# Windowed attention beside a routed feed-forward on eight cores: the first q/k products on four x tiles, and the v products spread over the attention units

## The chip, the cores and the metric

The program runs on the 8 cores of one Trainium2 chip. Each core has one of the 8 batch elements (2048 tokens of 1024 features, float32) and all weights; the cores exchange nothing. The metric is the device time of the slowest core, in microseconds (us). "TensorE" is the matrix engine, "VectorE", "ScalarE" and "GpSimd" the other compute engines, and "SyncE" issues most plain transfers.

## The reference

```python
xn = _layernorm(x, axis=-1)
x = x + attention(xn) + ffn(xn)
# attention: 16 heads of 64; windows of 256 queries, each sees its own 256 keys and 128 on either side
dots = einsum(q_window, k_window) * 64 ** -0.5   # masked outside the sequence
out  = softmax(dots) @ v_window @ w_proj.T + b_proj
# ffn: 8 experts, the 2 best of a token, mixed by the softmax of their two logits
act = (xt @ w0.T + b0) * silu(xt @ w1.T + b1)
out = sum over the 2 chosen experts of weight * (act @ w2.T + b2)
```

## The kernel before, in words

A core's tokens lie in 16 tiles of 128. The work has three stages.

**The start.** Every x tile is loaded (`load_x`, SyncE's queue, line 1103), its mean and variance are taken on VectorE (`LS`, line 818), a Newton step on VectorE makes the inverse deviations of up to four tiles at once (`NW`, lines 828 to 841), ScalarE normalizes to bf16 (`LN`, line 1024), SyncE stores the normalized tile to a scratch tensor in HBM for the later gathers (line 1123), TensorE turns it (`XT`, 8 transposes, line 374) and ScalarE copies the turned tile out of PSUM (line 1032). A tile's v is two products of 8 matmuls each, one for each half of the features (`V ti h`, line 384), which VectorE empties with the bias (line 848). q and k are made for chunks of four tiles (512 tokens): `QK c p w` is one product of 8 matmuls for chunk c and head pair p (line 400), q (w = 0) emptied by VectorE (line 858), k (w = 1) by ScalarE (line 1038). Before the attention stand tiles 0 to 7 (loaded, normalized, turned, with v of all eight), `GS` (column sums of the router's weights, line 389) and the 16 products of chunk 0.

**The attention.** 64 units, eight windows by eight head pairs. Unit u has the scores of unit u+1 (`S`, line 478; ScalarE takes the exponential, line 1050), then the unit's fill, then its own weighted sum `AV` (lines 501 and 506), which VectorE divides (lines 968 and 970). The fill is a list by hand, `fill[u]` in `build_order`: router logits (`LG`, `LT`), the second half of the tiles (`LS`, `NW`, `LN`, `XT`, `V`), the q/k products of chunks 1 to 3, the routing (`RT1` to `RT3`, all on VectorE: lines 868 to 906 and `route`, lines 641 to 807), the one-hot products that sort the tokens (`OHB` on VectorE, lines 924 and 926; `OH` on TensorE, line 436), the tables made of them (`TAB`, lines 941 to 953) and the output projection (`PROJ`, lines 448 and 452; added to x in `ob` on VectorE, line 961, stored by SyncE, line 1147, and the next x tile loaded into the same `ob`, line 1109). Window w needs v of tiles 2w-1 to 2w+2.

**The feed-forward.** 39 blocks of 128 sorted tokens go through the gathered expert weights (lines 537 and 561). GpSimd issues its transfers: after `s_tab` (set by `TAB`) three gathers of tokens (line 1182), then the first block's weights (lines 1205 to 1214), which wait for given attention units to be over.

What sets the order: **one list, `ORDER`, for all engines**. Each engine's program walks it and does its own part of each item, in that order, so nothing on an engine overtakes what stands ahead of it. Items that need a PSUM bank take them in turn: `GBANK` gives the items before `EARLY` eight banks, and those behind it two. An item on TensorE first waits (`ghead`) until the item that last had its bank was emptied. SyncE's and GpSimd's programs hold their transfers in program order, each on its own queue: SyncE's is q1 (hardware_dynamic), GpSimd's q0 (software_dynamic). GpSimd's first transfers are the weights wv (two halves, 16 KB float32 rows written as 8 KB bf16 rows), wqk (four parts, each for two head pairs) and b2p; they wait for x tiles 1, 5 and 7 (lines 1161 to 1167). An x tile is 128 rows of 4 KB, a normalized tile 128 rows of 2 KB, each part of wv and wqk 128 rows of 8 KB as written.

```python
EARLY = GUSE[("GS",)]
GBANK = [i % 8 if i < EARLY else i % 2 for i in range(len(GEV))]
def ghead(t, it):
    i = GUSE[it]
    j = GPREV[i]
    if j is not None:
        t.wait_ge(s_gd if GEV[j] == "D" else s_ga, GCNT[j])
    return gbank(it)
```

Of the kernel before, what the change touches and what calls it, by code (L numbers as in the profile page):

```python
# [19 lines left out]
NW = 8  # L20
# [6 lines left out]
KB = 1024  # L27
# [11 lines left out]


def build_order():
    o = [("LS", 0), ("NW", 0, 1), ("LN", 0), ("XT", 0), ("LS", 1), ("LS", 2), ("NW", 1, 2), ("V", 0, 0)]
    o += [("LN", 1), ("LN", 2), ("XT", 1), ("XT", 2), ("LS", 3), ("LS", 4), ("NW", 3, 2), ("LN", 3), ("LN", 4)]
    o += [("V", 1, 0), ("V", 2, 0), ("LS", 5), ("LS", 6), ("V", 0, 1), ("V", 1, 1), ("LS", 7), ("NW", 5, 3)]
    o += [("V", 2, 1), ("XT", 3), ("XT", 4), ("LN", 5), ("LN", 6), ("V", 3, 0), ("V", 4, 0), ("V", 3, 1), ("V", 4, 1)]
    o += [("XT", 5), ("LN", 7), ("XT", 6), ("V", 5, 0), ("XT", 7), ("V", 6, 0), ("V", 5, 1), ("V", 6, 1)]
    o += [("V", 7, 0), ("V", 7, 1), ("GS",)]
    for p in range(NP):
        o += [("QK", 0, p, 0), ("QK", 0, p, 1)]
    fill = {u: [] for u in range(64)}  # L50
    for p in range(8):
        fill[p].append(("LG", p))
        if p:
            fill[p].append(("LT", p - 1))
    for i in range(4):
        fill[2 * i + 1] += [("QK", 1, i, 0), ("QK", 1, i, 1)]
        fill[i] += [("LS", 8 + i)] + ([("NW", 8, 4)] if i == 3 else [])
        fill[3 + i] += [("LN", 8 + i)]
        fill[4 + i] += [("XT", 8 + i)]
        fill[5 + i] += [("LS", 12 + i)]  # L60
    for i in range(4):
        fill[8 + i] += [("QK", 1, 4 + i, 0), ("QK", 1, 4 + i, 1)]
    fill[8] = [("LT", 7)] + fill[8] + [("NW", 12, 4), ("RT1",), ("V", 8, 0)]
    fill[9] += [("RT2",), ("V", 8, 1), ("V", 9, 0)]
    fill[10] += [("V", 9, 1), ("RK",), ("GW", 0)]
    fill[11] += [("GW", 1), ("GW", 2), ("GW", 3), ("V", 10, 0)]
    fill[12] += [("V", 10, 1), ("V", 11, 0)]
    fill[13] += [("V", 11, 1)]
    fill[14] += [("PROJ", 0, 0), ("PROJ", 0, 1)]
    fill[15] += [("PROJ", 1, 0), ("PROJ", 1, 1)]  # L70
    for p in range(8):
        fill[16 + p] += [("QK", 2, p, 0), ("QK", 2, p, 1)]
        fill[32 + p] += [("QK", 3, p, 0), ("QK", 3, p, 1)]
    for i in range(9):
        fill[16 + min(i, 7)] += [("RT3", i)]
    for i in range(4):
        fill[18 + i] += [("LN", 12 + i)]
        fill[19 + i] += [("XT", 12 + i)]
    for i in range(8):
        fill[24 + i] += [("V", 12 + i // 2, i % 2)]  # L80
    for w in (1, 2, 3, 4, 5, 6):
        for i in range(4):
            fill[8 * (w + 1) + 2 * i + 1] += [("PROJ", 2 * w + i // 2, i % 2)]
    fill[24] += [("OHB", 0)]
    fill[25] += [("OH", 0)]
    fill[26] += [("OHB", 1)]
    fill[28] += [("OH", 1)]
    fill[29] += [("OHB", 2)]
    fill[33] += [("OH", 2)]
    fill[34] += [("OHB", 3)]  # L90
    fill[36] += [("OH", 3)]
    fill[37] += [("TAB",)]
    fill[62] += [("BX",)]
    o += [("S", 0, 0), ("S", 0, 1)]
    for u in range(64):
        if u + 1 < 64:
            o += [("S", u + 1, 0), ("S", u + 1, 1)]
        o += fill[u]
        o.append(("AV", u))
    for i in range(4):  # L100
        o.append(("PROJ", 14 + i // 2, i % 2))
    return o


ORDER = build_order()

GUSE = {}
# [4 lines left out]
        on_act = _it[0] in ("XT", "BX") or (_it[0] == "QK" and _it[3] == 1)  # L112
        GEV.append("A" if on_act else "D")

EARLY = GUSE[("GS",)]
GBANK = [i % 8 if i < EARLY else i % 2 for i in range(len(GEV))]
GPREV = [max([j for j in range(i) if GBANK[j] == GBANK[i]], default=None) for i in range(len(GEV))]
GCNT = [sum(1 for x in GEV[:i + 1] if x == GEV[i]) for i in range(len(GEV))]
# [2 lines left out]
def build_program():  # L121
# [23 lines left out]
    def sb(name, shape, dtype, off):  # L145
        return nc.alloc_sbuf_tensor_at(name, shape, dtype, offset=base + off)
# [39 lines left out]
    wqk = [wqk2[p // 2][:, (p % 2) * 2048:(p % 2 + 1) * 2048] for p in range(NP)]  # L186
    wv = [sb(f"wv{h}", [128, 8 * 512], BF16, 32 * KB + h * 8 * KB) for h in range(2)]
    xnT = [sb(f"xnT{i}", [128, 8 * 512], BF16, 48 * KB + i * 8 * KB) for i in range(2)]
    XSO = [64 * KB, 68 * KB, 160 * KB, 164 * KB] + [72 * KB + i * 4 * KB for i in range(4)]
    xs = [sb(f"xs{i}", [128, D], F32, XSO[i]) for i in range(8)]  # L190
    kr = [sb(f"kr{i}", [128, NP * 512], BF16, 72 * KB + i * 8 * KB) for i in range(2)]
    qr = [sb("qr0", [128, NP * 512], BF16, 144 * KB), sb("qr1", [128, NP * 512], BF16, 88 * KB)]
# [8 lines left out]
    xnr = [sb(f"xnr{i}", [128, D], BF16, XNO[i]) for i in range(10)]  # L201
# [70 lines left out]
    def sem(name):  # L272
        return stack.enter_context(nc.semaphore(name))
# [2 lines left out]
    d_cf = sem("d_cf")  # L276
    d_bvb = sem("d_bvb")
    d_x = [sem(f"d_x{i}") for i in range(8)]
    d_xn8 = sem("d_xn8")
    d_xn = [sem(f"d_xn{i}") for i in range(2)]  # L280
    d_xT = [sem(f"d_xT{i}") for i in range(2)]
    d_xres = [sem(f"d_xres{i}") for i in range(4)]
# [13 lines left out]
    s_g = sem("s_g")  # L296
# [47 lines left out]
    def xplace(ti):  # L344
        return ti if ti < 8 else ti % 4
# [264 lines left out]
    def dve_program(v):  # L610
# [201 lines left out]
        for it in ORDER:  # L812
            n = it[0]
            if n == "LS":
                ti = it[1]
# [27 lines left out]
            elif n == "V":  # L843
                ti, h = it[1:]
# [7 lines left out]
                v.tensor_copy(g_sb[:], gbank(it)[:, 0:8]).then_inc(s_gd, 1)  # L852
            elif n == "QK" and it[3] == 0:
                c, p, _w = it[1:]
                if c == 0 and p == 0:
                    v.wait_ge(d_xn8, 16 * 8)
                v.wait_ge(s_g, GUSE[it] + 1)
                v.tensor_scalar(out=qr[c % 2][:, p * 512:(p + 1) * 512], in0=gbank(it)[:], scalar1=bqk[:, p:p + 1],
                                scalar2=None, op0=ALU.add).then_inc(s_gd, 1)
# [3 lines left out]
            elif n == "LT":  # L863
                j = it[1]
# [46 lines left out]
            elif n == "GW":  # L911
                j = it[1]
# [42 lines left out]
            elif n == "PROJ":  # L955
                ti, h = it[1:]
# [144 lines left out]
    def sp_program(q):  # L1101
        def load_x(ti):
            q.dma_start(out=xs[xplace(ti)][:], in_=x_in[ti * 128:(ti + 1) * 128, :]).then_inc(d_x[xplace(ti)], 16)

        def load_xT(j):
            q.dma_start(out=xTc[j % 2][:], in_=xTc_in[j * 128:(j + 1) * 128, :]).then_inc(d_xT[j % 2], 16)

        def load_res(ti):
            q.dma_start(out=ob[OBI[ti]][:], in_=x_in[ti * 128:(ti + 1) * 128, :]).then_inc(d_xres[OBI[ti]], 16)

        load_x(0)
        q.dma_start(out=cf[:], in_=cf_in[:]).then_inc(d_cf, 16)
        for ti in range(1, 3):
            load_x(ti)
        q.dma_start(out=bvb[:], in_=bv_in[None, :].partition_broadcast(128)).then_inc(d_bvb, 16)
        for ti in range(3, 8):
            load_x(ti)
        for it in ORDER:
            n = it[0]
            if n == "LN":  # L1120
                ti = it[1]
                q.wait_ge(s_ln, ti + 1)
                q.dma_start(out=xn_hbm[ti * 128:(ti + 1) * 128, :],
                            in_=xnr[nplace(ti)][:]).then_inc(d_xn8 if ti < 8 else d_xn[ti % 2], 16)
                if 8 <= ti < 12:
                    load_x(ti + 4)
            elif n == "V" and it[1:] == (6, 1):
                q.wait_ge(s_g, GUSE[it] + 1)
                load_xT(0)
                load_xT(1)  # L1130
            elif n == "QK" and it[1] == 0 and it[3] == 0 and it[2] >= 4:
                q.wait_ge(s_g, GUSE[it] + 1)
                load_x(it[2] + 4)
            elif n == "LG" and it[1] + 2 < 8:
                q.wait_ge(s_g, GUSE[it] + 1)
                load_xT(it[1] + 2)
            elif n == "RT1":
                load_res(0)
                load_res(1)
            elif n == "PROJ" and it[2] == 1:  # L1140
                ti = it[1]
                q.wait_ge(s_gd, GCNT[GUSE[it]])
                if ti == 2:
                    q.wait_ge(s_ln, NT)
                    load_res(4)
                    load_res(5)
                q.dma_start(out=out_hbm[ti * 128:(ti + 1) * 128, :], in_=ob[OBI[ti]][:]).then_inc(d_o[OBI[ti]], 16)
                nt = [j for j in range(ti + 1, NT) if OBI[j] == OBI[ti]][:1]
                for j in nt:
                    q.wait_ge(d_o[OBI[ti]], obcount(ti))  # L1150
                    load_res(j)
            elif n == "TAB":

                q.wait_ge(s_g, GUSE[("XT", 15)] + 1)
                q.wait_ge(d_xn[0], 16 * 4)
                q.wait_ge(d_xn[1], 16 * 4)
                q.dma_start(out=bt[:], in_=bt_in[:]).then_inc(d_bt, 16)


    def pool_program(g):  # L1160
        g.wait_ge(d_x[1], 16)
        g.dma_start(out=wv[0][:], in_=wv_in[0:128, :]).then_inc(d_wv[0], 16)
        g.wait_ge(d_x[5], 16)
        g.dma_start(out=wv[1][:], in_=wv_in[128:256, :]).then_inc(d_wv[1], 16)
        g.wait_ge(d_x[7], 16)
        for p in range(NP // 2):
            g.dma_start(out=wqk2[p][:], in_=wqk_in[p * 128:(p + 1) * 128, :]).then_inc(d_qk[p], 16)
        g.dma_start(out=b2p[:], in_=b2p_in[:]).then_inc(d_b2p, 16)
# [24 lines left out]


        g.wait_ge(s_tab, 1)
        g.wait_ge(d_xn8, 16 * 8)
        g.wait_ge(d_xn[0], 16 * 4)
        g.wait_ge(d_xn[1], 16 * 4)
        g.wait_ge(s_g, max(GUSE[("QK", 3, 7, 1)], GUSE[("V", 15, 1)]) + 1)
# [135 lines left out]
```

## Time and profile before

| what | value |
|---|---|
| median of 3 runs | 1419.47 us (1418.1 to 1421.97) |
| the profiled execution's own time | 1425.04 us |
| its span (slowest core, core 3) | 1423.5 us |
| spans of the eight cores | 1381.1 to 1423.5 us |
| TensorE busy | 1274.8 us, 90% of the span |
| start, to the first scores | 0 to 96 us |
| attention, to the last projection | 96 to 476 us |
| feed-forward | 476 to 1423.5 us |

The profile is of one execution, on its slowest core, with times from the start of the span. PE is TensorE's matmuls, DVE is VectorE, ACT is ScalarE, POOL is GpSimd and SP is SyncE. "A <- B" behind a wait names what ended it.

### The profile page before, as it was taken

How to read it: one execution, taken by the hardware profiler on the slowest of the kernel's cores; microseconds unless marked ns; L12 is line 12 of the kernel's file. 1: busy time of each engine (PE TensorE's matmuls, PEld its weight loads, DVE VectorE, ACT ScalarE, POOL GpSimd, SP SyncE). 2: the span in 40 equal slices, each digit the busy share in tenths (PEclk: the TensorE clock that was granted, in tenths of full speed). 3: DMA queues.
4: the chain of work that ended last, by engine and by line, in shares of the span. 5: the costliest groups of instructions: out<-in, count | busy, mean ns of one | idle time of the engine just before them, and what ended most of it. 6: DMA issues, size and time to landing. Idle time of an engine off the chain costs nothing.

```text
span 1423.5 us, 27538 instructions; the slowest of 8 cores (1381.1 to 1423.5 us)
## 1 busy us (share of the span) xinstructions
PE 1274.8 (90%) x7530; PEld 617.6 (43%) x7530; DVE 699.6 (49%) x3290; ACT 458.6 (32%) x624; POOL 413.3 (29%) x402
## 2 busy tenths in 40 slices
PE   2899899889887799899998899999899999799996
PEld 1444344444443344344444344444444444344443
DVE  4425667886576444344443344444343444344441
ACT  2223435533464123223322223232222232233232
POOL 1000000000100144344543344444344444344442
PEclk9999999989999999999999999999999999999998
DMA  9935502311499749797789888779999599722122
GB/s 216 206 100 187 140 1 76 95 40 55 102 182 189 184 84 179 139 185 136 128 140 172 140 135 150 136 145 180 168 166 168 86 174 180 129 36 46 23 31 45
DMA packets 65640, 180.64 MB, mean 127 GB/s; under 512 B 39319, under 2 KB 39447, under 8 KB 55392
## 3 DMA queue, kind: packets, MB, share of 16 engines
q0 software_dynamic: 54704, 139.89, 57.1%
q1 hardware_dynamic: 10800, 38.98, 8.3%
q8 instruction: 79, 1.29, 0.4%
q14 instruction: 57, 0.47, 0.1%
HBM read 1034.90 MB, written 33.03 MB: 750 GB/s over the span
## 4 chain that ended last, share of the span: by engine, by line
PE 59%; DMA 30%; DVE 5%; issue 3%; DVEq 1%; ACT 1%; POOL 0%; SPq 0%; POOLq 0%; ACTq 0%
PE ps L561 26%; DMA wex<-wa,idx_k 14%; PE psav L537 12%; PE psg L400 6%; DMA wex<-wb,idx_k 5%; DMA out<-ob 4%; DMA sa<-wa,idx_s 4%; PE psg L452 3%; PE psg L408 2%; PE psg L384 2%; PE psg L548 2%; DMA xs<-x 1%; PE ps L384 1%; DMA ob<-x 1%; PE psav L501 1%
## 5 line engine op out<-in xcount | busy, mean ns | idle before, releaser
L561 PE MATMUL ps<-wex,xTb 128*128 x1872 | 429.1, 383 | 27.4 <-DMA wex<-wa,idx_k 27.2
L987 DVE STREAM_SHUFFLE ps<-cb 128x128 f32<-128x128 f32 x1248 | 285.5, 291 | 3.9 <-issue 1.1
L561 PEld LDWEIGHTS ps<-wex,xTb 128*128 128x128 bf16 x1872 | 180.5, 99 | 226.7 <-issue 37.6
L987 DVE LOAD_MASK_SELECT ps<-cb x1248 | 17.5, 14 | 497.2 <-ACT sil L1090 455.6
L537 PE MATMUL psav<-wex,acT 128*128 x936 | 221.9, 380 | 13.6 <-DMA wex<-wb,idx_k 13.6
L1063 ACT ACTIVATE acT<-psg 128x512 bf16<-128x512 bf16 x156 | 92.9, 595 | 366.9 <-PE psg L548 308.4
L1177 POOL DMA_INDIRECT wex<-wa,idx_k x114 | 114.0, 1000 | 237.3 <-PE ps L561 217.5
L1050 ACT ACTIVATE exp<-ps,c_shift 128x1024 bf16<-128x1024 f32 (+1 forms) x128 | 128.7, 1058 | 124.2 <-PE ps L478 119.1
L1090 ACT ACTIVATE sil<-ps 128x512 bf16<-128x512 f32 x156 | 93.1, 597 | 214.1 <-PE ps L561 198.9
L561 PE MATMUL ps<-sa,xTb 128*128 128x512 bf16 x624 | 143.9, 384 | 13.3 <-DMA sa<-wa,idx_s 11.8
L1177 POOL DMA_INDIRECT wex<-wb,idx_k x114 | 113.0, 991 | 116.7 <-PE psav L537 96.3
L537 PEld LDWEIGHTS psav<-wex,acT 128*128 128x128 bf16 x936 | 90.2, 98 | 116.5 <-issue 16.8
L968 DVE RECIPROCAL rc<-psav 128x256 f32<-128x256 f32 x64 | 112.3, 1754 | 19.9 <-PE psav L506 19.0
L400 PE MATMUL psg<-xnT,wqk 128*128 128x512 bf16 x512 | 116.7, 383 | 5.7 <-DVE vr L848 3.9
L1009 DVE TENSOR_TENSOR act<-ps,sil 128x512 bf16<-128x512 f32 x156 | 107.7, 690 | 24.7 <-PE ps L561 10.6
L1182 POOL DMA_INDIRECT xr<-xn_scratch,tok_g x39 | 39.2, 1006 | 230.0 <-PE psg L400 219.8
L561 PEld LDWEIGHTS ps<-sa,xTb 128*128 128x128 bf16 x624 | 59.9, 99 | 80.8 <-issue 18.0
L400 PEld LDWEIGHTS psg<-xnT,wqk 128*128 128x128 bf16 x512 | 48.3, 98 | 66.1 <-issue 12.9
L537 PE MATMUL psav<-sb,acT 128*128 128x512 bf16 x312 | 73.7, 379 | 0.0
L1177 POOL DMA_INDIRECT sa<-wa,idx_s x38 | 37.6, 990 | 121.5 <-PE ps L561 109.2
L1190 POOL DMA_INDIRECT out<-yb,tok_s x39 | 62.9, 1612 | 19.3 <-issue 10.0
L452 PE MATMUL psg<-wp,aot 128*128 128x512 bf16 x256 | 67.5, 411 | 0.0
(198 smaller groups left out, 1032.1 us busy)
## 6 DMA issues: line engine op xcount, KB each, us to landing
xs<-x SPq DMA_DIRECT2D x16, 512.0 KB, 6.1
xTc<-xTc SPq DMA_DIRECT2D x8, 1024.0 KB, 5.9
ob<-x SPq DMA_DIRECT2D x16, 512.0 KB, 4.3
out<-ob SPq DMA_DIRECT2D x16, 512.0 KB, 5.2
wex<-wa POOLq DMA_DIRECT2D x3, 2048.0 KB
xn_scratch<-xnr SPq DMA_DIRECT2D x16, 256.0 KB, 6.3
wqk<-wqk POOLq DMA_DIRECT2D x4, 1024.0 KB, 28.1
wex<-wb POOLq DMA_DIRECT2D x3, 1024.0 KB
```

The costliest lines, as they stand in the source:

```text
L400: m = t.matmul(ps[:], wqk[p][:, o:o + 128], xnT[c % 2][:, k * 512:(k + 1) * 512], start=k == 0, stop=k == 7)
L452: m = t.matmul(ps[:], aot[w % 2][:, o:o + 128], wp[:, p * D + h * 512:p * D + (h + 1) * 512], start=False, stop=p == NP - 1)
L537: m = t.matmul(psav[h][:], acT[s % 3][:, j * 128:(j + 1) * 128], rhs, start=nn == 0 and j == 0, stop=nn == 3 and j == 3)
L561: m = t.matmul(dst, xTb[b % 2][:, k * 128:(k + 1) * 128], rhs, start=False, stop=k == 7, skip_group_check=True)
L968: v.reciprocal(rc[u % 2][:], psav[u % 2][:, 256:512])
L987: m = v.stream_shuffle(bank[:, q * 128:(q + 1) * 128], cb[b % 2][:], [lane] * 32)
L1009: v.tensor_tensor(act[s % 2][:], ph0[s % 2], sil[s % 2][:], ALU.mult).then_inc(s_act, 1)
L1050: s.activation(out=e3, in_=p3, func=AF.Exp, bias=c_shift[:], scale=1.0 / 8.0).then_inc(s_exp, 1)
L1063: s.activation(out=acT[q % 3][:], in_=psg[0][:].bitcast(BF16)[:, 0:512], func=AF.Copy).then_inc(s_at, 1)
L1090: s.activation(out=sil[q % 2][:], in_=ph1[q % 2], func=AF.Silu).then_inc(s_sil, 1)
L1177: g.indirect_dma_start(out=out, out_offset=None, in_=table[:], in_offset=bass.IndirectOffsetOnAxis(ap=idx[:, b:b + 1], axis=0), bounds_che ...
L1190: g.indirect_dma_start(out=out_hbm[:], out_offset=bass.IndirectOffsetOnAxis(ap=tok_s[:, b:b + 1], axis=0), in_=yb[b % 2][:], in_offset=Non ...
```

## The change

The order of the start is rewritten. Only x tiles 0 to 3 are requested at once; tiles 4 to 7 are requested by SyncE behind the store of normalized tile 1. wv's second half and wqk are requested when x tile 3 has landed, no longer after tiles 5 and 7. v of tiles 0 to 3 alone stands ahead of chunk 0's q/k products; the statistics of tiles 4 to 7 stand between v and these products, their normalizing and turning among the products (`late`). v of tiles 4 to 15 goes into the attention units, one product to a unit: tile 4 in units 5 and 6, 5 in 8 and 9, 6 in 10 and 11, 7 in 12 and 13, 8 in 14 and 15, 9 in 17 and 19, 10 in 21 and 23, 11 in 24 and 25, and 12 to 15 in 26 to 33 (before: 8 to 11 in units 8 to 13, 12 to 15 in 24 to 31). `OHB`, `OH` and `TAB` stand one to four units later. `EARLY` is now the first q/k product, `GS` stands near the front, x tiles 4 to 7 land in another place in SBUF, and the stores of tiles 0 to 3 and 4 to 7 have a semaphore each: the first q waits for the first four stores, where it had waited for eight.

```diff
-    o = [("LS", 0), ("NW", 0, 1), ("LN", 0), ("XT", 0), ("LS", 1), ("LS", 2), ("NW", 1, 2), ("V", 0, 0)]
-    o += [("LN", 1), ("LN", 2), ("XT", 1), ("XT", 2), ("LS", 3), ("LS", 4), ("NW", 3, 2), ("LN", 3), ("LN", 4)]
-    o += [("V", 1, 0), ("V", 2, 0), ("LS", 5), ("LS", 6), ("V", 0, 1), ("V", 1, 1), ("LS", 7), ("NW", 5, 3)]
-    o += [("V", 2, 1), ("XT", 3), ("XT", 4), ("LN", 5), ("LN", 6), ("V", 3, 0), ("V", 4, 0), ("V", 3, 1), ("V", 4, 1)]
-    o += [("XT", 5), ("LN", 7), ("XT", 6), ("V", 5, 0), ("XT", 7), ("V", 6, 0), ("V", 5, 1), ("V", 6, 1)]
-    o += [("V", 7, 0), ("V", 7, 1), ("GS",)]
+    o = [("LS", 0), ("NW", 0, 1), ("LN", 0), ("XT", 0), ("LS", 1), ("LS", 2), ("NW", 1, 2), ("LS", 3), ("NW", 3, 1)]
+    o += [("GS",), ("V", 0, 0), ("LN", 1), ("LN", 2), ("XT", 1), ("XT", 2), ("LN", 3), ("V", 1, 0), ("V", 2, 0)]
+    o += [("XT", 3), ("V", 3, 0), ("V", 0, 1), ("V", 1, 1), ("V", 2, 1), ("LS", 4), ("LS", 5), ("V", 3, 1)]
+    o += [("LS", 6), ("LS", 7), ("NW", 4, 4)]
+    late = {0: [("LN", 4), ("LN", 5)], 1: [("XT", 4), ("LN", 6)], 2: [("XT", 5), ("LN", 7)], 3: [("XT", 6)], 4: [("XT", 7)]}
     for p in range(NP):
-        o += [("QK", 0, p, 0), ("QK", 0, p, 1)]
+        o += [("QK", 0, p, 0), ("QK", 0, p, 1)] + late.get(p, [])
...
+    for u, ti, h in ((5, 4, 0), (6, 4, 1), (12, 7, 0), (13, 7, 1), (14, 8, 0), (15, 8, 1), (17, 9, 0), (19, 9, 1),
+                     (21, 10, 0), (23, 10, 1), (24, 11, 0), (25, 11, 1)):
+        fill[u] += [("V", ti, h)]
...
-        fill[24 + i] += [("V", 12 + i // 2, i % 2)]
+        fill[26 + i] += [("V", 12 + i // 2, i % 2)]
...
     fill[24] += [("OHB", 0)]
-    fill[25] += [("OH", 0)]
-    fill[26] += [("OHB", 1)]
-    fill[28] += [("OH", 1)]
-    fill[29] += [("OHB", 2)]
-    fill[33] += [("OH", 2)]
-    fill[34] += [("OHB", 3)]
-    fill[36] += [("OH", 3)]
-    fill[37] += [("TAB",)]
+    fill[27] += [("OH", 0)]
+    fill[28] += [("OHB", 1)]
+    fill[31] += [("OH", 1)]
+    fill[32] += [("OHB", 2)]
+    fill[35] += [("OH", 2)]
+    fill[36] += [("OHB", 3)]
+    fill[38] += [("OH", 3)]
+    fill[39] += [("TAB",)]
...
-EARLY = GUSE[("GS",)]
+EARLY = GUSE[("QK", 0, 0, 0)]
...
-                if c == 0 and p == 0:
-                    v.wait_ge(d_xn8, 16 * 8)
+                if c < 2 and p == 0:
+                    v.wait_ge(d_xe[c], 16 * 4)
...
-        for ti in range(1, 3):
+        for ti in range(1, 4):
             load_x(ti)
         q.dma_start(out=bvb[:], in_=bv_in[None, :].partition_broadcast(128)).then_inc(d_bvb, 16)
-        for ti in range(3, 8):
-            load_x(ti)
...
+                if ti == 1:
+                    for j in range(4, 8):
+                        load_x(j)
+                if ti == 7:
+                    load_xT(0)
+                    load_xT(1)
...
-        g.wait_ge(d_x[5], 16)
+        g.wait_ge(d_x[3], 16)
         g.dma_start(out=wv[1][:], in_=wv_in[128:256, :]).then_inc(d_wv[1], 16)
-        g.wait_ge(d_x[7], 16)
         for p in range(NP // 2):
```

## Rows read from the trace of the kernel before

**Rows 1.** The page: busy time by engine, share of the span, instructions.

```profile
PE 1274.8 (90%) x7530; PEld 617.6 (43%) x7530; DVE 699.6 (49%) x3290; ACT 458.6 (32%) x624; POOL 413.3 (29%) x402
```

**Rows 2.** Stretches: us, busy PE PEld DVE ACT POOL, clock, DMA share, GB/s.

```profile
0.00:68.00 68.00, 37.62 (x206) 19.18 (x206) 32.72 (x95) 18.63 (x17) 4.16 (x11) 0.97 0.97 205
...
96.00:220.00 124.00, 111.56 (x778) 52.95 (x778) 75.70 (x144) 47.32 (x53) 0.56 (x1) 0.99 0.39 115
```

**Rows 3.** The timeline of the start: first v product, chunk 0's products, first scores.

```profile
24.72 3.57 PE L384 MATMUL psg<-wv,xnT 128*128 128x512 bf16 x8 [8.26 <-DMA wv<-wv]
...
68.26 27.79 PE L400 MATMUL psg<-xnT,wqk 128*128 128x512 bf16 x128
...
95.98 0.50 PE L478 MATMUL ps<-qr,kr 64*128 64x256 bf16 x6
```

**Rows 4.** DMA packets of each queue, 16 to 23 us: wv against x.

```profile
q0 software_dynamic: 116, 0.93, 81.9%
q1 hardware_dynamic: 120, 0.42, 18.9%
```

**Rows 5.** DMA packets of each queue, 40 to 64 us: wqk against stores.

```profile
q0 software_dynamic: 483, 3.56, 91.2%
q1 hardware_dynamic: 462, 0.85, 10.5%
```

**Rows 6.** From issue to landing: x tiles 6 and 7; stores issued at 36.6, 37.7.

```profile
DMA to landing us min/median/max: 20.3/20.6/20.8
...
DMA to landing us min/median/max: 12.4/15.6/18.8
```

**Rows 7.** VectorE's timeline: statistics of the last tile, first and last Newton step.

```profile
44.26 1.27 DVE L818 BATCH_NORM_STATS2 st<-xs 128x6 f32<-128x512 f32 x2
...
45.89 0.17 DVE L828 TENSOR_SCALAR mv<-mv 128x3 f32<-128x3 f32 x1
...
48.51 0.16 DVE L841 SCALAR_TENSOR_TENSOR nb<-mv,rs 128x3 f32<-128x3 f32 x1
```

**Rows 8.** Stretches (columns as in rows 2): unit 12, unit 13, units 18 to 25.

```profile
199.03:204.13 5.10, 5.10 (x44) 2.59 (x42) 3.57 (x4) 2.12 (x2) 0.00 (x0) 1.00 0.00 0
204.13:207.50 3.37, 3.37 (x36) 1.81 (x34) 2.87 (x3) 2.12 (x2) 0.00 (x0) 1.00 0.02 5
...
231.34:293.35 62.01, 53.13 (x382) 26.08 (x380) 50.74 (x149) 29.24 (x30) 0.00 (x0) 0.91 0.23 69
```

**Rows 9.** VectorE's timeline: a v emptied, then, behind the one-hot operands, a division.

```profile
282.19 0.68 DVE L848 TENSOR_TENSOR vr<-psg,bvb 128x512 bf16<-128x512 f32 x1
...
287.01 1.75 DVE L968 RECIPROCAL rc<-psav 128x256 f32<-128x256 f32 x1
```

**Rows 10.** TensorE's waits, 259 to 294 us: in total, times, longest.

```profile
PE psg L436 <- DVE vr L848: 2.9, 1, 2.9
PE psg L384 <- DVE ob L961: 2.0, 1, 2.0
```

**Rows 11.** The timeline: `TAB` to a division; unit 39's projection; GpSimd's first gather, load.

```profile
363.91 0.20 DVE L941 SCALAR_TENSOR_TENSOR rt<-tls 128x39 f32<-128x39 f32 x1
...
365.89 1.76 DVE L968 RECIPROCAL rc<-psav 128x256 f32<-128x256 f32 x1 [0.19 <-issue]
...
375.47 0.69 DVE L961 TENSOR_TENSOR ob<-ob,psg 128x512 f32<-128x512 f32 x1 [3.12 <-PE psg L452]
...
374.12 1.09 POOL L1182 DMA_INDIRECT xr<-xn_scratch,tok_g  x1 [219.78 <-PE psg L400]
...
377.78 0.60 POOL L1205 DMA_DIRECT2D wex<-wa  x1
```

**Rows 12.** `ob` load and store issued at 382.8 and 394.3 us; a late projection.

```profile
DMA to landing us min/median/max: 21.3/22.6/23.8
...
458.24 0.58 PE L448 MATMUL psg<-b2p,gwT 9*128 9x512 bf16 x1 [5.15 <-DVE ob L961]
458.75 3.59 PE L452 MATMUL psg<-wp,aot 128*128 128x512 bf16 x8
```

More of the change, by code:

```diff
@@ L62, in build_order @@
         fill[8 + i] += [("QK", 1, 4 + i, 0), ("QK", 1, 4 + i, 1)]
[L63 to L68, printed above, removed]
+    fill[8] = [("LT", 7)] + fill[8] + [("NW", 12, 4), ("RT1",), ("V", 5, 0)]
+    fill[9] += [("RT2",), ("V", 5, 1)]
+    fill[10] += [("V", 6, 0), ("RK",), ("GW", 0)]
+    fill[11] += [("GW", 1), ("GW", 2), ("GW", 3), ("V", 6, 1)]
+    for u, ti, h in ((5, 4, 0), (6, 4, 1), (12, 7, 0), (13, 7, 1), (14, 8, 0), (15, 8, 1), (17, 9, 0), (19, 9, 1),
+                     (21, 10, 0), (23, 10, 1), (24, 11, 0), (25, 11, 1)):
+        fill[u] += [("V", ti, h)]
     fill[14] += [("PROJ", 0, 0), ("PROJ", 0, 1)]
@@ L188, in build_program @@
     xnT = [sb(f"xnT{i}", [128, 8 * 512], BF16, 48 * KB + i * 8 * KB) for i in range(2)]
-    XSO = [64 * KB, 68 * KB, 160 * KB, 164 * KB] + [72 * KB + i * 4 * KB for i in range(4)]
+    XSO = [64 * KB, 68 * KB, 160 * KB, 164 * KB] + [112 * KB + i * 4 * KB for i in range(4)]
     xs = [sb(f"xs{i}", [128, D], F32, XSO[i]) for i in range(8)]
@@ L278, in build_program @@
     d_x = [sem(f"d_x{i}") for i in range(8)]
-    d_xn8 = sem("d_xn8")
+    d_xe = [sem(f"d_xe{i}") for i in range(2)]
     d_xn = [sem(f"d_xn{i}") for i in range(2)]
@@ L1123, in sp_program @@
                 q.dma_start(out=xn_hbm[ti * 128:(ti + 1) * 128, :],
-                            in_=xnr[nplace(ti)][:]).then_inc(d_xn8 if ti < 8 else d_xn[ti % 2], 16)
+                            in_=xnr[nplace(ti)][:]).then_inc(d_xe[ti // 4] if ti < 8 else d_xn[ti % 2], 16)
+                if ti == 1:
[4 more added lines that the diff above has]
+                    load_xT(1)
                 if 8 <= ti < 12:
                     load_x(ti + 4)
[L1127 to L1130, printed above, removed]
             elif n == "QK" and it[1] == 0 and it[3] == 0 and it[2] >= 4:
@@ L1195, in pool_program @@
         g.wait_ge(s_tab, 1)
-        g.wait_ge(d_xn8, 16 * 8)
+        for i in range(2):
+            g.wait_ge(d_xe[i], 16 * 4)
         g.wait_ge(d_xn[0], 16 * 4)
```

## The prediction

> **What bounds the kernel now.** I read the page first, then busy time by stretch, then the timeline of each stretch that the change touches, and last the DMA queues, because the change is about the order of requests. TensorE is busy for 90% of the span [rows 1]; the stretches show where it is not [rows 2]. In the start, 0 to 68 us, it works for 37.6 us only, while the DMA share is 0.97: the start waits for transfers. From 96 us on TensorE is the bound, 111.6 of 124 us in the first units. The first scores are at 95.98 us, straight behind the 16 q/k products, which take 27.79 us, 1.74 each [rows 3]. A v product has the same 8 matmuls and costs the same. So work taken out of the start and put into the units is free only where a unit has room, and the gain must come from an earlier first score.
>
> **The start.** What matters is when x tile 7 lands, for VectorE's list now has `LS` 4 to 7 and `NW` of tiles 4 to 7 ahead of the first q that it empties. The products from `EARLY` on have two banks, so TensorE makes q and k of pair 0 and stops at the third product until VectorE has emptied the first.
>
> The queues of SyncE and GpSimd share the DMA engines packet for packet: 116 packets of wv against 120 of x in 7 us [rows 4], 483 of wqk against 462 of stores in 24 us [rows 5], though a packet of the one carries two to four times what a packet of the other does. In this company 128 rows of x take 7 us x 128/120 = 7.5 us, and a store the same: the two stores issued at 36.6 and 37.7 us needed 12.4 and 18.8 us, so they landed 7.5 us apart [rows 6]. Each queue also keeps its order: tiles 6 and 7, behind others, needed 20.3 and 20.8 us [rows 6].
>
> In the changed kernel GpSimd has wv, wqk and b2p all requested by about 17 us (an estimate: tile 3 is now asked for ahead of bvb). From then to the end of wqk there is always a row of wv or wqk to pair with, 6 x 128 of them. On SyncE's queue stand, in this order, the stores of tiles 0 and 1, x tiles 4 to 7, the stores of 2 and 3. The last row of tile 7 is number 6 x 128 there: 6 x 7.5 = 45 us after 17, 62 us. The ends: tiles 6 and 7, issued 0.8 us apart, landed 1.2 apart [rows 6], and four times that after a request at 23 is 28 us; a pairing slower by a tenth is 67. I take the paired row, as it is the same two queues with the same loads. Counted the same way, the first part of wqk, third of the six loads, is there at about 39 us and the last at 62; the weights bind nothing here.
>
> The Trainium skill has a price for a transfer by itself ("DMA: Bandwidth & Descriptors", Anatomy of one DMA: some 2 us and the bytes over 436 GB/s). By it the 2.1 MB of the four tiles are in 6.8 us after a request at 23, at about 30 us (an estimate), and the sum would be some 26 us less. The 20 us of a tile in company [rows 6] speak against it.
>
> From 62 us on: statistics of tile 7 until the Newton step can begin, 45.89 - 44.26 = 1.6 us, the Newton step 48.67 - 45.89 = 2.8 [rows 7], the first q emptied in 0.75 (as the estimate for 512 columns; a v takes 0.68 [rows 9]): 67.2 us. Then 14 products x 1.74 = 24.4; four turned tiles at 1.0 each (an estimate: eight short transposes, and as long until ScalarE frees a bank) = 4; and TensorE starts slowly after idle time: the first v product took 3.57 us where one takes 1.74 later [rows 3], +1.8. First scores at 97.4: **+1.4 us** (from -4.5 to +6, by the pairing). TensorE then stands from about 42 to 67 us. On this step all hangs: the change does not do what it says, since "only tiles 0 to 3" holds for TensorE's operands and not for VectorE's line. That the first q also waits for the stores of tiles 2 and 3 costs nothing more: they are last in this queue, but alone by then, and `NW` covers them; without that cover it is some 2 us.
>
> **The units.** There are eight more v products in the units than before: units 5, 6, 14, 15, 17, 19, 21, 23, 32 and 33 gain one, units 9 and 12 lose one. Unit 12, with two, took 5.10 us and unit 13, with one, 3.37 [rows 8]: a product costs its whole 1.73.
> - Units 5 to 15: 4 - 2 = 2 products, **+3.5**, nothing hidden, as TensorE is full there.
> - Units 17 to 23: unit 17 pays 1.73. In units 18 to 25 TensorE has 53 busy of 62 us [rows 8]; VectorE's routing, with its drains, sets the pace. There a product costs what VectorE adds, 0.6 to 0.7 us [rows 9], x 3. In all **+3.6** (from 2 to 7).
> - Units 24 to 31: as many v as before, but `OH` stands three units behind its `OHB`. `OHB` keeps VectorE from 282.87 to 287.01, 4.1 us [rows 9]; TensorE stood 2.9 us for it and 2.0 for a late `ob` [rows 10], at a granted clock of 0.91 in this stretch [rows 8]. What is late next is the v product of unit 26, whose bank VectorE empties behind the same 4.1 us; it starts about when `OH` had started, but with a unit's `AV` and scores already done, and one `OHB` less falls in the stretch. **-4.6** (from -7 to 0).
> - Units 32 to 39: two v, +3.5; `OHB` 2 now stands between a v and the next q, so that TensorE has some 4.9 us of work (two products, `AV`, scores) while VectorE has 0.7 + 4.1 + 2.2 + 0.75 = 7.8, a stall of 2.9. **+6.4** (from 3.5 to 8).
> - `TAB`, 2.0 us of VectorE [rows 11], now in unit 39, with short units behind it: **+1** (0 to 2).
>
> Sum of the units: **+9.9**.
>
> **The hand-over.** GpSimd's first gather waited for the last q/k product, 374.12 us, and its first weight load was issued at 377.78 [rows 11]. Now it waits for `TAB` behind the projection of the same unit, 375.47 + 0.69 + 2.0 = 378.2: 4 us later against the attention, and with it the first block's weights. Before, the `ob` load issued at 382.8 ran beside these and needed 21.3 us, the store behind it 23.8; at the end of this row of loads and stores TensorE stood 5.15 us for `ob`, and the projection behind it took 3.59 us [rows 12] where the clock is full 1.9. With the weights 4 us later that load gets through first, and the stall is met. I take **-5** (from -7, stall and slow matmuls, to +3, the weights' lateness coming out at the end instead). The feed-forward itself is untouched.
>
> **Sum.** +1.4 + 9.9 - 5 = +6.3 us on the profiled execution's 1425.0, so 1431.3; the median of the runs, 1419.5, is 5.6 lower, so **1425.8** is forecast. About 0.3%, 4.3 us, is what a measurement of this kernel can tell from no change.
>
> **Rivals.**
> 1. *Faster: tile 7 is in time.* If x tiles keep the 1.2 us of two in a row beside wqk [rows 6], VectorE is through `NW` by 35 us; the place is the third q/k product. Then wqk's last part, at 62 us, decides: scores at 62 + 4 x 1.74 = 69, up to 71 with a turned tile, -26 us, and with +9.9 - 5 the time is about 1398. It begins to decide when tile 7 lands before some 45 us. For it: a tile alone is quick. Against it: what a tile in company took [rows 4 to 6]. The price that the Trainium skill gives ("DMA: Bandwidth & Descriptors", Anatomy of one DMA) would make this case. Chance 0.13.
> 2. *No change: the units swallow the v products.* If VectorE and not TensorE sets the pace up to unit 39, the units cost +4 instead of +9.9: 1420. For it: units 18 to 25; against it: units 12 and 13 [rows 8]. Chance 0.22.
> 3. *Slower still: the hand-over pays.* The weights, 4 us later, end 4 us later, and the stall stays: +3 instead of -5, 1434. For it: loads of `ob` and weights run side by side all through that stage [rows 12]. Chance 0.15.
>
> The forecast case has 0.50; its own range, from the bounds of its terms, is 1419 to 1433.
>
> **Chances and range.** Faster: rival 1 and a little of rival 2, 0.16. Within 0.3%: most of rival 2 (0.16) and the lower part of the forecast (0.11), 0.27. Slower: the rest, 0.57. The range leaves out most of rival 1 and the upper end of rival 3: 1406 to 1437.
>
> **What would show it.** Right: q0 and q1 with like packet counts from 17 to 61 us; tile 7 landing near 62; TensorE idle from about 42 to 67, its third product of chunk 0 waiting for VectorE's first q; first scores near 97; units 14 and 15 longer by 1.7 us each; no wait of 2.9 us for `OH` in unit 25; GpSimd's first weight load 4 us later against unit 39, and no wait for a late `ob`. Wrong: first scores before 85 us, which only an early tile 7 can give.

## The result and the profile after

The changed kernel takes 1449.56 us (median of 10 runs, 1440.35 to 1456.43) against 1420.72 us of the kernel before beside it: ratio 1.0203, 95% interval 1.0168 to 1.0238. A second comparison, experiment 9, gives 1.0148 (1.01 to 1.0195). The kernel is slower, by 29 us in the first comparison and 19 in the second, where 6.3 were forecast; both times lie above the forecast's 1406 to 1437. The profiled execution took 1438.8 us (span 1437.2, core 5).

Page of the changed kernel: busy time by engine. TensorE does the same work in a longer span [rows 1].

```profile
PE 1280.9 (89%) x7530; PEld 619.7 (43%) x7530; DVE 699.9 (49%) x3290; ACT 458.3 (32%) x624; POOL 413.3 (29%) x402
```

Timeline of its start, TensorE (start us, us, line, tiles, count, and in brackets the idle time before with what ended it):

```profile
41.98 3.62 PE L400 MATMUL psg<-xnT,wqk 128*128 128x512 bf16 x16
67.05 6.19 PE L400 MATMUL psg<-xnT,wqk 128*128 128x512 bf16 x16 [21.46 <-DVE qr L858]
...
74.28 3.61 PE L400 MATMUL psg<-xnT,wqk 128*128 128x512 bf16 x16 [0.59 <-ACT kr L1038]
...
98.87 0.50 PE L478 MATMUL ps<-qr,kr 64*128 64x256 bf16 x6
```

VectorE's timeline there, then how long x tiles 4 to 7 took to land, then the packets of the two queues from 23 to 54 us:

```profile
61.51 1.29 DVE L818 BATCH_NORM_STATS2 st<-xs 128x6 f32<-128x512 f32 x2 [0.29 <-DMA xs<-x]
...
65.96 0.75 DVE L858 TENSOR_SCALAR qr<-psg,cf 128x512 bf16<-128x512 f32 x1
```

```profile
DMA to landing us min/median/max: 22.7/34.0/39.4
```

```profile
q0 software_dynamic: 593, 4.33, 82.9%
q1 hardware_dynamic: 593, 1.81, 19.2%
```

The start went much as forecast: 593 packets of each queue, tile 7 (issued at 22.0) landed 39.4 us later at 61.4, TensorE stood for 21.5 us until VectorE had emptied the first q, and the first scores came at 98.87, not 95.98 [rows 3].

TensorE's waits for units 24 to 39 (294 to 396 us; in total, times, longest) and for the end of the attention (440 to 500 us), and GpSimd's first gather and weight load:

```profile
PE psg L384 <- DVE vr L848: 4.2, 2, 3.2
PE psg L384 <- DVE qr L858: 3.0, 1, 3.0
```

```profile
PE psg L448 <- DVE ob L961: 8.0, 2, 5.5
```

```profile
397.45 1.09 POOL L1181 DMA_INDIRECT xr<-xn_scratch,tok_g  x1 [236.78 <-issue]
...
401.11 1.18 POOL L1205 DMA_DIRECT2D wex<-wa  x2
```

Stretches of unit 12, now with one v product, and of unit 15, now with one more (columns as in rows 2):

```profile
204.89:208.26 3.37, 3.37 (x36) 1.80 (x34) 2.87 (x3) 2.12 (x2) 0.00 (x0) 1.00 0.00 0
...
219.30:226.97 7.67, 7.67 (x54) 3.39 (x52) 4.24 (x5) 2.12 (x2) 0.00 (x0) 1.00 0.40 137
```

Unit 12 lost 1.73 [rows 8] and unit 15, 5.83 before, gained 1.84: a product costs its time there. GpSimd's first gather comes 1.1 us behind the division of unit 39 (396.4), where it came 3.0 ahead of it (377.1) before: 4 us later against the attention, as forecast, and the weights with it. The wait of 2.9 us for `OH` [rows 10] is gone, but the v product of unit 26 waits 3.2 for VectorE in its place; unit 33's 3.0 is the one forecast; and `ob` is still late, now at the last projections.

To see where the time went, one table: for each profiled execution, the mean over its eight cores of the time between marks (S0 is the first exponential, a unit ends where its division begins, E is the first SiLU of the feed-forward).

```
us                 S0  u0-15 u16-23 u24-31 u32-39 u40-63  to E     E   to end
before           94.6  123.4   60.8   43.9   52.4   86.6  21.0  482.8  919.7
after            99.0  127.7   67.2   41.3   60.6   80.6  23.6  499.9  923.8
e1_x_first       86.0  127.8   67.2   40.9   61.0   80.0  23.8  486.7  923.2
e2_stats_later   97.0  130.9   67.0   41.1   60.9   79.5  26.8  503.1  920.7
e3_delay        127.0  122.6   60.9   44.4   52.4   86.4  21.4  515.0  922.9
e4_thin          99.4  127.7   65.4   40.2   61.4   80.1  24.6  498.7  924.1
e5_stores_first  83.1  130.8   67.0   41.2   60.7   80.5  26.0  489.4  934.9
e6_stats_early   77.6  126.8   67.2   40.0   61.9   81.0  27.6  482.2  932.0
e7_masks_back   100.0  127.7   67.2   43.9   55.8   88.2  22.0  504.8  929.7
e8_v_last        99.9  127.8   65.4   39.3   61.6   81.2  23.8  499.1  927.8
e9_after_again   98.1  127.8   67.2   41.0   60.8   79.7  24.6  499.2  922.5
e10_masks_split  77.8  127.4   65.4   37.9   56.3   85.4  22.3  472.4  922.6
e11_half_rows    78.0  127.4   65.4   38.3   56.3   76.0  25.4  466.8  924.5
```

The names are those of the experiments below; the programs of e1 to e4, e5 to e8 and e9 to e11 ran on one chip each. In the timed runs the second chip was 6 to 7 us slower for the kernel before (mean of its cores 1411.1 against 1404.2 and 1405.0), which fits its larger last column.

### The profile page after: what moved, and what is told of

It reads as the page before. It is cut to its first block, busy times and chain, and to the rows that moved or that the text cites. A ratio compares the mean times of both kernels' runs of the same rounds, so it can differ in the third digit from the quotient of the medians.

```text
span 1437.2 us, 27538 instructions; the slowest of 8 cores (1413.0 to 1437.2 us)
## 1 busy us (share of the span) xinstructions
PE 1280.9 (89%) x7530; PEld 619.7 (43%) x7530; DVE 699.9 (49%) x3290; ACT 458.3 (32%) x624; POOL 413.3 (29%) x402
## 4 chain that ended last, share of the span: by engine, by line
PE 57%; DMA 32%; DVE 5%; issue 3%; DVEq 1%; ACT 1%; SPq 0%; POOL 0%; POOLq 0%; ACTq 0%
PE ps L561 26%; DMA wex<-wa,idx_k 18%; PE psav L537 11%; PE psg L400 6%; DMA out<-ob 5%; DMA wex<-wb,idx_k 4%; PE psg L384 3%; DMA xs<-x 3%; PE psg L452 2%; PE psg L408 2%; DMA sa<-wa,idx_s 2%; PE psg L548 1%; PE ps L478 1%; PE psav L501 1%; PE psav L506 1%
## 5 line engine op out<-in xcount | busy, mean ns | idle before, releaser
L561 PE MATMUL ps<-wex,xTb 128*128 x1872 | 433.6, 386 | 38.6 <-DMA wex<-wa,idx_k 38.3
L400 PE MATMUL psg<-xnT,wqk 128*128 128x512 bf16 x512 | 120.6, 389 | 30.4 <-DVE qr L858 21.5
```

The lines of the kernel that those rows point to most:

```text
L400: m = t.matmul(ps[:], wqk[p][:, o:o + 128], xnT[c % 2][:, k * 512:(k + 1) * 512], start=k == 0, stop=k == 7)
L561: m = t.matmul(dst, xTb[b % 2][:, k * 128:(k + 1) * 128], rhs, start=False, stop=k == 7, skip_group_check=True)
```

## The experiments

**1. x tiles requested first.** Does VectorE's line hold the first q, and through it the scores?

```diff
+        for ti in range(4, 8):      # right behind bvb, no longer behind store 1
+            load_x(ti)
...
+        g.wait_ge(d_x[7], 16)       # ahead of wqk
```

> The changed kernel, with x tiles 4 to 7 requested right behind bvb and wqk held until tile 7 has landed; the order of the engines' work is untouched. Theory A (the start is lost because VectorE's statistics of tile 7 wait for a tile that is paired packet for packet with wqk): tile 7 lands near 30 us instead of 61, TensorE's 21 us wait for the first q is gone, the last wqk part (near 65 us) decides, first scores at 70 to 75 us instead of 99, and the whole is 24 to 28 us faster than the changed kernel, that is within 0.5% of the kernel before (0.998 to 1.005). Rival (the two banks, the turned tiles or the slow clock cost the time, not the tile): first scores stay above 90 us.

1430.29 us, ratio 1.0061 (1.002 to 1.0101). The slowest core's TensorE:

```profile
53.98 5.76 PE L400 MATMUL psg<-xnT,wqk 128*128 128x512 bf16 x16 [5.17 <-DVE qr L858]
...
85.36 0.50 PE L478 MATMUL ps<-qr,kr 64*128 64x256 bf16 x6
```

Tile 7 landed at 33.0, and scores and time fell with it (S0 by 13.0 us). But 85.4 is neither expectation's number: on VectorE the statistics of tiles 4 to 7 and `NW`, with the last v among them, still stand ahead of the first q, from 42.7 to 52.9, so the third product starts at 54, though wqk's first part was there at 45.

**2. Statistics behind the products.** Tile 7 lands at 61 as in the change, but VectorE needs it only late.

```diff
-    ... ("LS", 4), ("LS", 5), ("V", 3, 1)]
-    o += [("LS", 6), ("LS", 7), ("NW", 4, 4)]
+    late = {2: [("LS", 4)], 3: [("LS", 5)], 4: [("NW", 4, 2), ("LN", 4), ("LN", 5)], 5: [("LS", 6), ("XT", 4), ("XT", 5)],
+            6: [("LS", 7)], 7: [("NW", 6, 2), ("LN", 6), ("LN", 7)]}
```

> The changed kernel with its requests as they are, but the statistics, normalizing and turning of tiles 4 to 7 moved behind and between chunk 0's products (x tiles 4 to 7 lie elsewhere in SBUF, and the first two xTc loads come behind the store of tile 5). Theory A: the same transfers at the same times, tile 7 still near 61 us, but nothing on VectorE stands behind it, so first scores at 70 to 76 us, and about 24 us faster than the changed kernel: 0.998 to 1.006 of the kernel before. If what holds the first products is the weights (wqk late beside x), first scores stay above 90 us.

1451.65 us, ratio 1.0221 (1.0163 to 1.028): nothing won. VectorE, then TensorE:

```profile
62.61 0.75 DVE L859 TENSOR_SCALAR qr<-psg,cf 128x512 bf16<-128x512 f32 x1 [20.28 <-DMA xn_scratch<-xnr]
```

```profile
63.71 18.91 PE L401 MATMUL psg<-xnT,wqk 128*128 128x512 bf16 x80 [18.72 <-DVE qr L859]
...
92.19 0.50 PE L479 MATMUL ps<-qr,kr 64*128 64x256 bf16 x6
```

The first q now waits 20.3 us for the stores of tiles 2 and 3, which stand behind tile 7 in SyncE's queue; scores above 90 us had been put down to late weights, but the wait shown is that of the stores. The scores are 6.7 us earlier than in the change, but the last two `LN` stand ahead of the first exponential, and TensorE then waits 5.2 us for it.

**3. A bare delay.** What is a later first score worth?

```diff
-                for k in range(8):
+                for k in list(range(8)) * 10:   # GS, ten times
```

> The kernel before with nothing but a delay: the router's column sums (GS, 1.85 us) are made ten times over, 16.7 us more of TensorE ahead of the q/k products. Theory A (a later start of the attention passes one to one, the feed-forward is untouched): every core 16 to 17 us longer, ratio 1.0115 to 1.012. Theory B (the feed-forward of the slowest core gets longer when it begins later, or when the cores begin it closer together): more than 1.015, with the extra time behind the first block.

It came out twice as long as meant, S0 32.4 us later: from 70 to 98 us these narrow products ran at a granted clock of 0.50 to 0.51, the lower of TensorE's two levels, where the first of them, up to 70 us, had 1.00. Ratio 1.0172 (1.0112 to 1.0233), the mean of the cores 29.2 us higher. In this run a delay of the start is passed on about one for one, and what stands behind it keeps its lengths to 1 us in every column up to E.

**4. Thin v products.** The v products of units 17, 19, 21 and 23 do one of their eight matmuls (tiles 9 and 10).

```diff
+                nk = 1 if ti in (9, 10) else 8
```

> The changed kernel, where the v products of tiles 9 and 10 (units 17, 19, 21, 23) do one matmul of their eight (the output is wrong in what hangs on those tiles): TensorE's part of them falls from 1.73 to 0.22 us, VectorE's stays. If VectorE's routing sets the pace there, as forecast, units 18 to 23 end at most 2 us earlier (and unit 17 1.5). If a product costs its whole TensorE time, unit 23 ends about 6 us earlier against the first scores (4 x 1.5).

One run, 1438.64 us; it leaves 7 of 8 matmuls of these products out. Units 16 to 23 take 65.4 and not 67.2 us: of the 6.4 us that the change costs there, leaving out some 6 us of matmuls gives back only 1.8. Why, shows unit 19 on core 5. Kernel before, after, thin:

```profile
237.49 3.63 PE L400 MATMUL psg<-xnT,wqk 128*128 128x512 bf16 x16
...
238.97 1.75 DVE L968 RECIPROCAL rc<-psav 128x256 f32<-128x256 f32 x1
```

```profile
247.99 1.75 DVE L968 RECIPROCAL rc<-psav 128x256 f32<-128x256 f32 x1
...
250.15 0.68 DVE L848 TENSOR_TENSOR vr<-psg,bvb 128x512 bf16<-128x512 f32 x1
...
250.98 1.89 PE L400 MATMUL psg<-xnT,wqk 128*128 128x512 bf16 x8 [0.85 <-DVE vr L848]
```

```profile
246.97 1.75 DVE L969 RECIPROCAL rc<-psav 128x256 f32<-128x256 f32 x1
...
249.14 0.68 DVE L849 TENSOR_TENSOR vr<-psg,bvb 128x512 bf16<-128x512 f32 x1
...
249.97 1.89 PE L401 MATMUL psg<-xnT,wqk 128*128 128x512 bf16 x8 [2.36 <-DVE vr L849]
```

Before, q and k fill the two banks while VectorE routes and divides. With v first, v and q fill them; k has v's bank and starts only when v is emptied behind the division, 3.0 us after the division began, whether v took 1.9 us or 0.4. A whole product goes out from under VectorE's stretch: the unit is 9.22 us long in both, 7.37 before. (Units 17, 21 and 23 do get shorter by the thinning, by 0.8, 0.9 and 0.4 us.)

**5. Stores first as well.** Experiment 2 with the stores of tiles 2 and 3 ahead of tiles 4 to 7.

```diff
-                if ti == 1:
+                if ti == 3:
                     for j in range(4, 8):
                         load_x(j)
```

> The changed kernel with the statistics, normalising and turning of tiles 4 to 7 spread behind the products of chunk 0 (as in the run before it that left the stores behind the tiles), and the stores of tiles 0 to 3 now ahead of x tiles 4 to 7 in SyncE's queue. Theory (first q is held first by tile 7 in VectorE's line, and with that gone by the stores of tiles 2 and 3 behind tile 7): both are gone, the third product starts by 50 us, the last weights (about 61 us) decide, first scores at 71 to 77 us against 98.9, time 20 to 26 us below the changed kernel, ratio to before 0.998 to 1.004. Rival (a third wait holds the place: the weights themselves, or VectorE standing for tiles 6 and 7 among the q's): first scores at 85 us or later, ratio over 1.006.

1437.39 us, ratio 1.0043 (1.001 to 1.0076).

```profile
48.85 0.75 DVE L859 TENSOR_SCALAR qr<-psg,cf 128x512 bf16<-128x512 f32 x1 [5.57 <-DMA xn_scratch<-xnr]
```

```profile
49.94 20.11 PE L401 MATMUL psg<-xnT,wqk 128*128 128x512 bf16 x80 [4.01 <-DVE qr L859]
...
79.61 0.50 PE L479 MATMUL ps<-qr,kr 64*128 64x256 bf16 x6
```

The third product starts at 50, as the theory has it; both waits are shown. The scores at 79.6 miss its 77: two turned tiles and their waits stand ahead of the last four products, and the exponential again waits for `LN`. The time came down less than expected: with S0 at 83.1, E is at 489.4, still 6.6 us behind the kernel before.

**6. Statistics early.** Experiment 1 with everything of tiles 4 to 7 among the v products.

```diff
+    o += [("GS",), ("LS", 4), ("V", 0, 0), ("LS", 5), ...
+    o += [("V", 2, 0), ("LS", 6), ("LS", 7), ("XT", 3), ("V", 3, 0), ("V", 0, 1), ("NW", 4, 4), ("V", 1, 1)]
+    o += [("LN", 4), ..., ("LN", 7), ("V", 2, 1), ("V", 3, 1), ("XT", 4), ..., ("XT", 7)]
+    late = {}
```

> The changed kernel with x tiles 4 to 7 requested right behind bvb, wqk held until tile 7 has landed (as in the run of that kind before), and the statistics, Newton step, normalising and turning of tiles 4 to 7 placed among the v products of the start, so that nothing of tiles 4 to 7 stands between the products of chunk 0. Theory (VectorE's line ahead of the first q is what held that run's scores at 86): first q emptied at about 47 us, 14 products without gaps, the last weights at 65 us decide, first scores at 75 to 79 us, ratio 0.999 to 1.004. Rival (the 13 us that the earlier requests won are all that there is, the weights hold the rest): first scores at 84 to 86 us, ratio 1.004 to 1.008.

1433.72 us, ratio 1.0034 (0.9999 to 1.007). TensorE of the slowest core:

```profile
51.14 26.06 PE L400 MATMUL psg<-xnT,wqk 128*128 128x512 bf16 x120 [1.30 <-ACT xnT L1032]
77.13 0.50 PE L478 MATMUL ps<-qr,kr 64*128 64x256 bf16 x6
```

15 products in one go, S0 17.0 us earlier than before the change, as expected. Yet E is where it was (482.2 against 482.8): the units take back all that this start wins.

**7. Masks back.** `OHB`, `OH` and `TAB` in their old units, the rest as changed. ("Masks" here are the one-hot operands that `OHB` makes.)

> The changed kernel with OHB, OH and TAB in the units that the kernel before has them in (24 to 37); the start and the v products stay. By the prediction's own terms units 24 to 31 give back 4.6 us, unit 33's stall of 2.9 and TAB's 1 go, and the hand-over gives back 5: about 6 us slower than the changed kernel, ratio 1.024. By the trace after the change (units 24 to 31 won 2.5 to 3.9, unit 33 lost 3.0, TAB and the hand-over won 3.4 together against unit 39): 2 to 4 us slower, ratio 1.021 to 1.024. Rival (the moved masks cost more than they give; the hand-over is not what it was taken for): faster than the changed kernel by 3 us or more, ratio 1.018 or less.

1447.40 us, ratio 1.0136 (1.0096 to 1.0175) on that chip; E 4.9 us later than in the changed kernel. TensorE's waits, 280 to 400 us, then 440 to 500 us:

```profile
PE psg L436 <- DVE vr L848: 4.8, 1, 4.8
```

```profile
PE psg L448 <- DVE ob L961: 12.9, 1, 12.9
```

By the table the moved masks win 2.6 us in units 24 to 31, lose 4.8 in 32 to 39 and win 7.6 in 40 to 63, of which 1.6 go back before E: 3.8 us in all; 1.0 of the 4.9 is the start, which the masks don't touch. So in the traces the later weights do pay, by the `ob` that then comes through sooner: TensorE's waits for it at the end of the attention sum to 10.4 us here and to 6.3 in the changed kernel (means of the cores). The timed runs don't show it: the ratio is below both of the changed kernel's, at the value that the rival expected, and the mean of the cores is 19.6 us above the kernel before, against 21.0 in experiment 9 on another chip.

**8. v last in its unit** (units 17, 19, 21, 23).

> The changed kernel with the v products of units 17, 19, 21 and 23 behind the other work of their units and not ahead of it. Theory (a product there costs 1.6 us though VectorE only adds 0.65 to its list and cutting the product to an eighth frees only 0.5, because first in the unit its emptying stands behind the division of the unit before, so TensorE waits for VectorE and then VectorE for TensorE): the stretch from the end of unit 15 to that of unit 23 falls from 67.2 to 62 to 65 us, against 60.8 before the change. Rival (the product costs its time wherever it stands): 66 to 68 us. The time follows by the same few us: ratio 1.017 to 1.020 or 1.020 to 1.022.

1445.25 us, ratio 1.0113 (1.0061 to 1.0165). The ratio lies below both expectations, the E of the trace (499.2) next to that of the changed kernel. Units 16 to 23: 65.4, just past the theory's 65. The place counts, but 4.6 of the 6.4 us stay. By unit (means of the cores), the change cost 1.72, 1.85, 1.55 and 1.20 us in units 17, 19, 21 and 23; with v last it is 1.72, 1.38, 0.61 and 0.84. In units 21 and 23 the product then costs about what VectorE adds; in unit 19 most of it still counts, as it stands behind the projection, where TensorE has no more gap to fill.

**9. The changed kernel again**, beside 10 and 11.

> The changed kernel itself, on the chip of the two versions beside it. If what it loses ahead of the feed-forward (17 us in the mean of the cores) is all that is the change's own, the ratio is 1.012 to 1.015 and the means of the cores lie 17 to 21 us apart; if the feed-forward is lengthened by the change as well, as the first comparison (1.0203) reads, the ratio is 1.018 or more and the means lie 24 us or more apart.

1444.62 us, ratio 1.0148 (1.01 to 1.0195), means of the cores 1426.0 against 1405.0: 21.0 us apart. That is the first expectation, at its upper edge, though the interval reaches the 1.018 of the second: what is lost ahead of the feed-forward, 16.4 us at E, is most of it.

**10. A version: masks in pieces.** Experiment 6, v last as in 8, and:

```diff
+    for j, u in enumerate((24, 25, 26, 27, 28, 29, 30, 31, 32, 33, 33, 34, 35, 36, 37, 37)):
+        fill[u] += [("OHB", j // 4, j % 4)]
...
-                for i in range(8):
+                for i in range(2 * q, 2 * q + 2):
```

> A version: the start with the statistics of tiles 4 to 7 early (first scores at 77.6 us), the v products of units 17, 19, 21 and 23 last in their units, and OHB cut in pieces of about 1 us, one in nearly every unit from 24 to 37, with OH in units 28, 32, 35 and 38 and TAB in 38. Theory (a 4 us burst of VectorE holds one of TensorE's two banks and is not hidden, pieces of 1 us are): units 24 to 39 fall from 101.9 us to 92 to 96, first expert product 6 to 9 us earlier than without, ratio 0.995 to 0.999. Rival (the late ob at the end of the attention takes it back, as its chain of loads and stores runs beside the same weights): units as expected, but the first expert product at 479 us or later, ratio 1.001 to 1.004.

1412.70 us, ratio 0.9921 (0.9882 to 0.9959): faster than both kernels on this chip. Units 24 to 39 take 94.2 us (experiment 6: 101.9), units 16 to 23 65.4 (67.2), as in experiment 8. TensorE's longest waits for VectorE there, first experiment 6, then this version:

```profile
PE psg L384 <- DVE vr L848: 4.2, 2, 3.2
PE psg L384 <- DVE qr L858: 3.0, 1, 3.0
```

```profile
PE psg L382 <- DVE ob L960: 4.0, 1, 4.0
PE psg L434 <- DVE qr L856: 1.0, 1, 1.0
```

Both waits behind a whole `OHB` are gone; the 4.0 is that of unit 24's v behind the last of the routing.

**11. The same with weights in half rows** (first block's loads of 2 MB in two halves of the columns).

```diff
+            for c in range(2):
+                g.dma_start(out=wad[0][i][:, c * 4096:(c + 1) * 4096],
+                            in_=wa_in[i][0:128, c * 4096:(c + 1) * 4096]).then_inc(d_a[i], 16)
```

> The version before it with the first block's four loads of 2 MB cut into two halves of the columns each, so that their packets are 8 KB and not 16. Theory (ob's loads and stores are served one packet for one packet of the weights, so they take half as long beside packets of half the size): each ob transfer beside them takes 8 to 14 us and not 14 to 28, the two stalls of 5 us for ob at the end of the attention go, first expert product 6 to 10 us earlier than in the version before, ratio lower by 0.004 to 0.007. Rival (the queues share bytes, or the weights come as much later as ob comes earlier): the same first expert product within 3 us, the same ratio within 0.002.

1409.17 us, ratio 0.9895 (0.9832 to 0.9958), the fastest, though not apart from 10 by its interval. `ob` transfers issued from 365 to 452 us, version 10, then 11; then the one wait for `ob` of version 10 at 440 to 480 us, which 11 no longer has:

```profile
DMA to landing us min/median/max: 4.4/16.8/23.3
```

```profile
DMA to landing us min/median/max: 12.9/14.1/21.2
```

```profile
PE psg L446 <- DVE ob L960: 5.7, 1, 5.7
```

E comes 5.6 us earlier, the stall of 5.7 is gone; but the transfers took a sixth less in the median, not half, so only the end of the theory is confirmed, and why the stall went is not shown.

## Why the prediction was wrong

The direction and the mechanism of the start were right; the price of a v product in units 19 to 23 was not, and most other terms cost more, or won less, than forecast. Term by term, forecast against the table's means (after less before):

```
                         forecast  measured
start to first scores       +1.4      +4.4   (slowest cores +2.9)
units 0 to 15               +3.5      +4.3
units 16 to 23              +3.6      +6.4
units 24 to 31              -4.6      -2.6
units 32 to 39, with TAB    +7.4      +8.2
unit 40 to E                -5        -3.4
feed-forward                 0        +4.1
sum                         +6.3     +21.4
```

- **The start.** Paired rows, tile 7 at 62, an idle TensorE to 67 and VectorE's line as the cause all came out; experiments 1, 5 and 6 bring the scores forward by taking them away. Too small was the term for the products behind it: the first two took 6.19 us, at a granted clock of 0.56 from 67 to 73 us behind 21 us of idle time, where the forecast has 5.3; and a turned tile took 1.2 to 1.35 us, its wait of 0.6 to 0.7 for k included, not 1.0. From 23 to 54 us the two queues moved 593 packets each. The Trainium skill states the rule ("DMA: Bandwidth & Descriptors", Queues, rings and completion order): the DMA engines take turns between queues, a packet each; 593 against 593 agrees. The Trainium skill's price that the prediction cites ("DMA: Bandwidth & Descriptors", Anatomy of one DMA) is a fit for GpSimd's path, while x tiles go by SyncE's queue; by the estimate from it tile 7 would have landed at about 30 us, and it landed at 61.4.
- **"That the first q also waits for the stores of tiles 2 and 3 costs nothing more"** held, and so did its "some 2 us": in experiment 2 tile 7 landed at 61.1 and the first q came at 62.6. What the prediction didn't draw from it is that these stores hold the same place almost as long as the tile does: with VectorE's line alone repaired, q stood 20.3 us for them (experiment 2), and nothing was won.
- **"There a product costs what VectorE adds, 0.6 to 0.7 us"** is the step that failed in the units. It cost 1.6: (6.4 - 1.73) / 3. The busy shares of units 18 to 25 [rows 8] said that TensorE had room; with v first in its unit, two banks in turn keep it from using that room, since the third product waits for the emptying of the first (experiment 4). With v last the three products cost 0.9 each (experiment 8), so the place in the unit is more than half of the miss, and the rest is mostly unit 19. In units 0 to 15 the products cost 3.2 us for the 3.5 forecast; the other 1.0 is unit 0, for which the prediction has no term.
- **Units 24 to 31** won less, as a wait of 3.2 us took the place of `OH`'s 2.9. The prediction named it and took it for smaller. Unit 33's stall was right to 0.1 us (3.0 for 2.9).
- **The hand-over** had the right sign, shown by the trace of experiment 7 (7.6 us by the end of unit 63), but "the stall is met" failed: TensorE's wait for `ob`, 5.2 to 10.9 us before by core and 8.6 in the mean, became, on seven of the eight cores, two waits, of 6.3 together in the mean, and on the profile's slowest cores it grew from 5.2 to 8.0. The prediction had read it on the core where it was shortest.
- **"The feed-forward itself is untouched"** holds for its work. The 4.1 us are not shown to come from the change: the unchanged code of experiment 3, only later, has 922.9 too. In the timed runs the means of the cores follow E within 5 us for all programs (against the kernel before, at E and in the mean: e10 -10.4 and -9.9, e11 -16.0 and -16.1, e9 +16.4 and +21.0). What makes up the last 4 us, and the further 8 of the first comparison of medians, stays open.
- The errors did not cancel: each term came out on the slow side of its forecast. The rival "the units swallow the v products" is refuted, "the hand-over pays" as well. Rival 1 was priced too low: with tile 7 landed at 33 us the scores come at 85.4, not 69 to 71, as VectorE's line still holds the first q (experiment 1), and with that line cleared as well at 77.1, as 15 products then run without a gap from 51.1 (experiment 6).

## What to carry to other kernels

A busy share below 1 is not by itself room for more work: with two buffers taken in turn, ask which product a new one pushes out from under the other engine's stretch, and price that product in full. A statement such as "needs only tiles 0 to 3" has to hold for every queue and list that stands ahead of the consumer, and when one wait is lifted the next in the same place must be lifted with it. Work of an engine that stops another in bursts of 4 us can be worth cutting into pieces of 1 us and spreading: here that, on a repaired start and with v last in four units, turned 1.5 to 2% slower into 0.8% faster.

## Not expected of the hardware

The cores seem to go in pairs (0 and 1, 2 and 3, and so on). In all 52 pairs of the 13 profiled executions the two times from E to the end differ, by 5 to 25 us, and in 43 of them the core whose E came later has the longer one: in the changed kernel core 1 (E at 502.3) ends at 1431.4, 929.1 us later, and core 0 (E at 498.0) at 1413.0, 915.0 later. Paired in other ways (0 with 2, 3 or 4, and so on) the two times come as close as 0.1 us, and the later core has the longer one in 30 to 36 of 52. In 10 of the 13 executions the slowest core, which is the metric, is one that comes second in its pair; what a pair shares was not tried.
